# Gated recurrent cells on one NeuronCore: the steps that follow the cells, taken into the chunk sequence two chunks later

## The chip, the cores and the metric

One core of one Trainium2 chip runs the kernel. The metric is the device time of one execution in microseconds (us); less is better. The engines are TensorE (PE, with its weight loads PEld), VectorE (DVE), ScalarE (ACT), GpSimd (POOL) and SyncE (SP, which issues most DMAs).

## What is computed

A graph layer on 3327 nodes with 128 channels, followed by an attention block with routed experts. The change lies at the end of the graph layer, where two gated recurrent cells take the normalised state h, one with the neighbours' sum and one with the graph attention's output:

```python
def _gru_cell(x, hstate, Wih, Whh, bih, bhh):
    gi = x @ Wih.T + bih
    gh = hstate @ Whh.T + bhh
    ir, iz, inn = jnp.split(gi, 3, axis=1)
    hr, hz, hn = jnp.split(gh, 3, axis=1)
    r = jax.nn.sigmoid(ir + hr)
    z = jax.nn.sigmoid(iz + hz)
    n = jnp.tanh(inn + r * hn)
    return (1.0 - z) * n + z * hstate
...
edge_output = _gru_cell(node_support, h, edge_Wih, edge_Whh, edge_bih, edge_bhh)
...
node_output = _gru_cell(edge_support, h, node_Wih, node_Whh, node_bih, node_bhh)
return de[:, None] * edge_output + dn[:, None] * node_output
...
x = x + _L0_gnn_ref(...)
x = x + _L0_ffn_ref(_layernorm(x, axis=-1)[None], ...)
```

The diagonals `de` and `dn` are the same here, so the kernel adds the two cells and scales the sum once. The layer norm of the second line needs the mean and the variance of each new row of x.

## The kernel before

The nodes are padded to 3328 = 26 blocks of 128. The kernel is a row of programs, each a block of hand-written instruction lists, one for each engine, with semaphores between them; all engines meet at the end of a block. The program in question is `gru_program` (line 1185). It works on the transposed state (channels in partitions, nodes along the columns), in seven **chunks** of `QCH`: six of 4 blocks (512 columns) and a last one of 2 blocks (256 columns). A chunk has two **halves**, the edge cell (g = 0) and the node cell (g = 1), each with four of the eight PSUM banks.

For one half, PE multiplies the input and h by six 128x128 weights (`gates`, L1217 to L1220), ACT makes the two sigmoids (L1242), DVE the candidate's argument (L1269, L1272), ACT the tanh (L1246), and DVE mixes (L1277, L1280, and L1284 for the edge half; L1290 and L1294 for the node half, which ends with the sum of both cells in `OT`). Semaphores let PE run at most two halves ahead of DVE (`s_slot`), and ACT's buffers likewise (`s_gfree`). `chunk_loop` (L1317) runs the six full chunks as a loop of the hardware (`Fori`, L1320), on PE, ACT and DVE each, and the last chunk after it, written out.

When all chunks are done, a second pass over the chunks follows, here called the **tail**:

- PE turns `OT` back, block by block (L1228), into banks 0 and 1 by turns, a chunk as soon as DVE has freed its bank.
- DVE adds each block, times the diagonal, to the rows X of x and sums each row (L1301, with an accumulator read), then makes the chunk's negative means (L1305).
- ACT squares each block's rows about the mean and sums the squares into `spread` (L1253, with an accumulator read).

SP loads x into X at the start of the program. The next program, `qkv_program` (L1338), starts when all engines are through. Its ACT begins with a square root of `spread` (L1426), its DVE with the reciprocal of that (L1380).

Of the kernel before, what the change touches and what calls it, by code (L numbers as in the profile page):

```python
# [5 lines left out]
P = 128  # L6
N = 3327
NB = (N + P - 1) // P
NP = NB * P
C = 128  # L10
# [10 lines left out]
BANK = 512  # L21
# [31 lines left out]
QCH = [(4 * c, min(4, NB - 4 * c)) for c in range((NB + 3) // 4)]  # L53

ALU = mybir.AluOpType
ACT = mybir.ActivationFunctionType
# [5 lines left out]
ds = bass.ds  # L62
# [1122 lines left out]
def gru_program(nc, t, T):  # L1185

    NS, X, HTR, EST, OT = (T[k] for k in ("NS", "X", "HTR", "EST", "OT"))
    nk = len(QCH)
    with ExitStack() as ctx:
        sem = lambda name: ctx.enter_context(nc.semaphore(name))  # L1190
        tile = lambda name, shape: ctx.enter_context(nc.sbuf_tensor("u_" + name, shape, F32))
        ps = ctx.enter_context(nc.psum_tensor("u_ps", [P, 8, BANK], F32))
        wi, wh, bi, bh, brz = T["wi"], T["wh"], T["bi"], T["bh"], tile("brz", [P, 2, 3])
        rz, pre, cand, mix = (tile(n, [P, 2, 2 * BANK]) for n in ("rz", "pre", "cand", "mix"))
        s_in, s_brz, s_slot, s_mm, s_rz, s_pre, s_cand, s_mix, s_o, s_to, s_x2, s_gfree = map(
            sem, ("u_in", "u_brz", "u_slot", "u_mm", "u_rz", "u_pre", "u_cand",
                  "u_mix", "u_o", "u_to", "u_x2", "u_gfree"))
        s_mean = sem("u_mean")
        s_gw = T["s_gw"]
        block = ctx.enter_context(nc.Block())  # L1200

        @block.sync
        def _(sp):
            sp.dma_start(X, t["x"].rearrange("(b p) c -> p b c", p=P)).then_inc(s_in, 16)
            sp.wait_ge(s_in, 16)

        @block.tensor
        def _(pe):
            pe.wait_ge(s_gw, 16 * 8)

            def gates(c0, c, w):
                for g, src in enumerate((NS, EST)):
                    pe.wait_ge(s_slot, 2 * c + g + 1)
                    b = 4 * g
                    s, h = src[:, ds(c0, w)], HTR[:, ds(c0, w)]
                    for k in range(2):
                        pe.matmul(ps[:, b + k, 0:w], wi[:, g, k * C:(k + 1) * C], s, start=True, stop=False)  # L1217
                        pe.matmul(ps[:, b + k, 0:w], wh[:, g, k * C:(k + 1) * C], h, start=False, stop=True)
                    pe.matmul(ps[:, b + 2, 0:w], wi[:, g, 2 * C:3 * C], s, start=True, stop=True)
                    pe.matmul(ps[:, b + 3, 0:w], wh[:, g, 2 * C:3 * C], h, start=True,  # L1220
                              stop=True).then_inc(s_mm, 1)
            chunk_loop(pe, gates)
            for k, (b0, nb) in enumerate(QCH):
                pe.wait_ge(s_o, max(2 * nk - 1, 2 * k + 2))
                if k >= 2:
                    pe.wait_ge(s_x2, QCH[k - 2][0] + QCH[k - 2][1])
                for b in range(nb):
                    m = pe.transpose(ps[:, k % 2, b * P:(b + 1) * P], OT[:, (b0 + b) * P:(b0 + b + 1) * P],  # L1228
                                     T["eye"][:])
                m.then_inc(s_to, 1)  # L1230

        @block.scalar
        def _(a):
            a.wait_ge(s_brz, 1)

            def act(c0, c, w):
                for g in range(2):
                    b = 4 * g
                    a.wait_ge(s_mm, 2 * c + g + 1)
                    a.wait_ge(s_gfree, 2 * c + g + 1)  # L1240
                    for k in range(2):
                        i = a.activation(rz[:, g, k * BANK:k * BANK + w], ps[:, b + k, 0:w], ACT.Sigmoid,  # L1242
                                         bias=brz[:, g, k:k + 1])
                    i.then_inc(s_rz, 1)
                    a.wait_ge(s_pre, 4 * c + 2 * g + 2)
                    a.activation(cand[:, g, 0:w], pre[:, g, 0:w], ACT.Tanh,  # L1246
                                 bias=bi[:, g, 2:3]).then_inc(s_cand, 1)
            chunk_loop(a, act)
            for k, (b0, nb) in enumerate(QCH):
                a.wait_ge(s_mean, k + 1)  # L1250
                away = (mix, pre)[b0 // 16].rearrange("p g (b c) -> p (g b) c", c=C)
                for b in range(b0, b0 + nb):
                    a.activation(away[:, b % 16, :], X[:, b, :], ACT.Square,  # L1253
                                 bias=T["nmean"][:, b:b + 1], accum_out=T["spread"][:, b:b + 1])

        @block.vector
        def _(v):
            v.sem_inc(s_slot, 2)
            v.sem_inc(s_gfree, 2)
            v.wait_ge(s_gw, 16 * 8)  # L1260
            v.tensor_tensor(brz[:], bi[:], bh[:], ALU.add).then_inc(s_brz, 1)

            def cells(c0, c, w):
                for g in range(2):
                    b = 4 * g
                    m = 2 * c + g
                    v.wait_ge(s_rz, m + 1)

                    v.scalar_tensor_tensor(pre[:, g, 0:w], ps[:, b + 3, 0:w], bh[:, g, 2:3],  # L1269
                                           rz[:, g, 0:w], ALU.add, ALU.mult).then_inc(s_pre, 1)  # L1270
                    v.wait_ge(s_pre, 2 * m + 1)
                    v.tensor_tensor(pre[:, g, 0:w], pre[:, g, 0:w], ps[:, b + 2, 0:w],  # L1272
                                    ALU.add).then_inc(s_pre, 1)
                    v.wait_ge(s_pre, 2 * m + 2)
                    v.sem_inc(s_slot, 1)
                    v.wait_ge(s_cand, m + 1)
                    v.tensor_tensor(mix[:, g, 0:w], HTR[:, ds(c0, w)], cand[:, g, 0:w],  # L1277
                                    ALU.subtract).then_inc(s_mix, 1)
                    v.wait_ge(s_mix, 3 * m + 1)
                    v.tensor_tensor(mix[:, g, 0:w], mix[:, g, 0:w], rz[:, g, BANK:BANK + w],  # L1280
                                    ALU.mult).then_inc(s_mix, 1)
                    v.wait_ge(s_mix, 3 * m + 2)
                    if g == 0:
                        v.tensor_tensor(OT[:, ds(c0, w)], mix[:, g, 0:w], cand[:, g, 0:w],  # L1284
                                        ALU.add).then_inc(s_mix, 1)
                        v.wait_ge(s_mix, 3 * m + 3)
                        v.sem_inc(s_o, 1)
                        v.sem_inc(s_gfree, 1)
                    else:
                        v.tensor_tensor(mix[:, g, 0:w], mix[:, g, 0:w], cand[:, g, 0:w],  # L1290
                                        ALU.add).then_inc(s_mix, 1)
                        v.wait_ge(s_mix, 3 * m + 3)
                        v.sem_inc(s_gfree, 1)
                        v.tensor_tensor(OT[:, ds(c0, w)], OT[:, ds(c0, w)], mix[:, g, 0:w],  # L1294
                                        ALU.add).then_inc(s_o, 1)
            chunk_loop(v, cells)
            v.wait_ge(s_in, 16)
            for k, (b0, nb) in enumerate(QCH):
                v.wait_ge(s_to, k + 1)
                for b in range(b0, b0 + nb):  # L1300
                    v.scalar_tensor_tensor(X[:, b, :], ps[:, k % 2, (b - b0) * P:(b - b0 + 1) * P],  # L1301
                                           T["dcol"][:, b:b + 1], X[:, b, :], ALU.mult, ALU.add,
                                           accum_out=T["sums"][:, b:b + 1]).then_inc(s_x2, 1)
                v.wait_ge(s_x2, b0 + nb)
                v.tensor_scalar(T["nmean"][:, b0:b0 + nb], T["sums"][:, b0:b0 + nb], -1.0 / C, None,  # L1305
                                ALU.mult).then_inc(s_mean, 1)


def turned_to(engine, s_tr, s_out, ps, dst, scale):

    for k, (b0, nb) in enumerate(QCH):
        engine.wait_ge(s_tr, k + 1)
        engine.activation(dst[:, b0 * P:(b0 + nb) * P], ps[:, k % 2, 0:nb * P], ACT.Copy,
                          scale=scale).then_inc(s_out, 1)


def chunk_loop(engine, body):  # L1317

    full = NP // BANK
    with engine.Fori(0, full) as c:  # L1320
        body(c * BANK, c, BANK)
    body(full * BANK, full, NP - full * BANK)


def stack_parts(sp, T, g):
# [900 lines left out]
def build(nc, t, out):  # L2226

    with ExitStack() as ctx:
# [7 lines left out]
        with ExitStack() as graph:  # L2236
# [19 lines left out]
            with ExitStack() as c1:  # L2256
# [27 lines left out]
                with ExitStack() as c6:  # L2284
                    big = lambda name: c6.enter_context(nc.sbuf_tensor(name, [P, NP], F32))[:]
                    T["X"] = XR[:]
                    T["OT"] = big("OT")
                    gru_program(nc, t, T)
# [116 lines left out]
```

## Time and profile before

| | us |
|---|---|
| median of 3 runs | 1575.12 (1573.73 to 1575.2) |
| the profiled execution, its own time | 1577.1 |
| its span in the trace | 1575.3 |
| busy: PE, DVE, ACT | 1410.0, 1065.2, 658.0 |

The trace counts from the start of the span. `gru_program` works from about 761 to 850.5 us of it. "Busy" is the time in which an engine had an instruction in hand, over all stages; what one stage is worth is read from that stage's own rows. In the rows of the timeline, the bracket at the end says how long the engine was idle ahead of the row, and who ended that. PEclk is the granted clock of TensorE, as a share of its full 2.4 GHz.

### The profile page before, as it was taken

The page shows a single profiled execution, that of the slowest core. Times are in us where ns is not written, and L with a number is a line of the kernel's source. Part 1 is how long each engine was busy: PE and PEld are TensorE (multiplying, and loading weights), DVE is VectorE, ACT ScalarE, POOL GpSimd, SP SyncE. Part 2 cuts the span into 40 slices and gives each one's busy share as a digit, 9 for nine tenths or more (in the row PEclk, how much of TensorE's full clock was granted, in tenths as well). Part 3 has the DMA queues.
Part 4 walks back from the last instruction along what each step waited for, and adds up shares of the span by engine and source line. Part 5 has one row for each costly group of instructions (what it writes and reads, how often), then busy time and mean ns, then how long its engine had stood idle before and what let it go on. Part 6 is the DMA issues. An engine that isn't in the chain of part 4 may idle for free. (4 is left out here: it accounts for less than half of the span.)

```text
span 1575.3 us, 23212 instructions
## 1 busy us (share of the span) xinstructions
PE 1410.0 (90%) x9610; PEld 711.8 (45%) x9610; DVE 1065.2 (68%) x1525; ACT 658.0 (42%) x582; POOL 101.2 (6%) x109
## 2 busy tenths in 40 slices
PE   4899999699999999999895687898999999799992
PEld 4344448344444444444343333332333333477771
DVE  5565754788888888886376958778776765135653
ACT  3000001777677767775355212343434534443330
POOL 0000000000000000000000000000000003600366
PEclk9899999799999999999896859999999999999996
DMA  5577641422232232210102144000000002112233
GB/s 167 181 255 229 217 153 46 178 87 87 100 116 87 87 113 104 87 44 0 46 0 105 31 122 133 2 2 1 2 2 2 1 1 61 58 42 59 75 84 102
DMA packets 58588, 128.70 MB, mean 82 GB/s; under 512 B 6853, under 2 KB 43757, under 8 KB 54765
## 3 DMA queue, kind: packets, MB, share of 16 engines
q1 hardware_dynamic: 55149, 120.31, 23.2%
q0 software_dynamic: 3328, 6.82, 1.5%
q8 instruction: 80, 1.31, 0.3%
q14 instruction: 31, 0.25, 0.0%
HBM read 109.52 MB, written 13.76 MB: 78 GB/s over the span
## 5 line engine op out<-in xcount | busy, mean ns | idle before, releaser
L746 PE MATMUL m_G<-room,m_hw 128*128 128x512 f32 (+1 forms) x1092 | 442.4, 565 | 6.4 <-DVE room L688 6.4
L746 PEld LDWEIGHTS m_G<-room,m_hw 128*128 128x128 f32 x1092 | 208.5, 191 | 242.2 <-issue 225.6
L1739 DVE TENSOR_REDUCE t_pm<-t_M 128x1 f32<-128x512 f32 (+3 forms) x392 | 232.5, 631 | 99.9 <-PE t_M L1571 63.4
L1696 ACT ACTIVATE t_pt<-t_S 128x2048 f32<-128x2048 f32 (+1 forms) x98 | 166.5, 1699 | 271.1 <-PE t_S L1628 175.6
L1571 PE MATMUL t_M<-KA,QA 96*32 96x512 bf16 (+3 forms) x1568 | 139.4, 378 | 29.5 <-DVE t_pm L1739 24.5
L424 PE MATMUL a_ps<-a_at,H 128*128 128x512 f32 (+1 forms) x364 | 158.2, 587 | 1.6 <-ACT NS L413 0.9
L688 DVE TENSOR_TENSOR room<-room 128x3328 f32<-128x3328 f32 x42 | 150.8, 3619 | 7.0 <-ACT room L716 4.4
L682 DVE TENSOR_SCALAR room<-NM,Ecol 128x3328 f32<-128x3328 f32 x52 | 101.6, 1953 | 64.4 <-PE m_G L746 64.0
L1571 PEld LDWEIGHTS t_M<-KA,QA 96*32 96x32 bf16 x1568 | 39.0, 96 | 167.8 <-DVE t_pm L1739 144.1
L718 ACT ACTIVATE room<-room 128x3328 f32<-128x3328 f32 x26 | 77.4, 2977 | 80.6 <-DVE room L682 80.6
L1620 PE MATMUL t_S<-Q,K 32*128 32x512 f32 (+3 forms) x880 | 105.9, 561 | 2.2 <-ACT t_pt L1696 1.2
L424 PEld LDWEIGHTS a_ps<-a_at,H 128*128 128x128 f32 x364 | 69.2, 196 | 85.1 <-issue 82.7
L1648 PE MATMUL t_O<-t_pt,V 128*32 128x512 f32 (+3 forms) x880 | 95.9, 521 | 0.6 <-ACT t_rec L1689 0.5
L1656 PE MATMUL t_D<-t_pt,ones 128*32 128x512 f32 (+3 forms) x880 | 93.8, 511 | 0.0
L721 ACT ACTIVATE room<-NM,EcolN 128x3328 f32<-128x3328 f32 x26 | 80.0, 3077 | 15.1 <-PE m_G L746 15.1
L716 ACT ACTIVATE room<-room 128x3328 f32<-128x3328 f32 x26 | 77.4, 2977 | 20.5 <-DVE room L682 20.5
L1842 POOL DMA_INDIRECT xtable<-R,x_slot x52 | 50.5, 971 | 524.0 <-DVE x_slot L1936 508.8
L724 ACT ACTIVATE room<-room 128x3328 f32<-128x3328 f32 x26 | 77.4, 2979 | 0.8
L338 DVE TENSOR_SCALAR room<-a_at 128x1792 fp8e4<-128x1792 f32 (+1 forms) x52 | 53.4, 1026 | 33.4 <-DMA a_at<-in_adjT 32.4
L2045 DVE TENSOR_TENSOR e_hh<-e_sg,e_ps 128x341 f32<-128x341 f32 x66 | 33.7, 510 | 60.7 <-ACT e_sg L2112 51.1
L413 ACT COPY NS<-a_ps 128x512 f32<-128x512 f32 (+1 forms) x7 | 3.4, 567 | 169.9 <-PEq L486 111.8
L2112 ACT ACTIVATE e_sg<-e_ps 128x341 f32<-128x341 f32 x66 | 30.1, 457 | 89.9 <-PE e_ps L2182 89.8
(301 smaller groups left out, 1741.0 us busy)
## 6 DMA issues: line engine op xcount, KB each, us to landing
a_at<-in_adjT SPq DMA_DIRECT2D x26, 896.0 KB, 4.8
room<-in_adjT SPq DMA_DIRECT2D x14, 1664.0 KB, 6.7
a_at<-in_adjT SPq DMA_DIRECT2D x26, 768.0 KB, 4.4
XR<-in_adjT SPq DMA_DIRECT2D x6, 1664.0 KB, 7.0
H<-in_adjT SPq DMA_DIRECT2D x6, 1664.0 KB, 6.9
e_xt<-xtable SPq DMA_DIRECT2D x15, 256.0 KB, 3.1
ytable<-e_y SPq DMA_DIRECT2D x15, 256.0 KB, 2.4
q_cs<-in_rope SPq DMA_DIRECT2D x1, 3328.0 KB, 11.0
```

The lines of the kernel that those rows point to most:

```text
L424: m = pe.matmul(ps[:, a:a + w], H[:, b.row, :], at[:, b.slot, a:a + w], start=b.start, stop=False, skip_group_check=True)
L682: v.tensor_scalar(ys[n % NY], NM[:, h, :], Ecol[:, b * EROWS + h:b * EROWS + h + 1], 0.0, ALU.add, ALU.min).then_inc(s_z, 1)
L688: v.tensor_tensor(ys[n % NY], ys[n % NY], slots[b % NA], ALU.mult).then_inc(s_w, 1)
L716: a.activation(ys[n % NY], ys[n % NY], ACT.Exp).then_inc(s_y, 1)
L721: a.activation(ys[(n + 2) % NY], NM[:, 2, :], ACT.Relu, scale=-1.0, bias=EcolN[:, b * EROWS + 2:b * EROWS + 3]).then_inc(s_relu, 1)
L746: m = pe.matmul(G[:, k, 0:w], hw[:, b % 2, h * C:(h + 1) * C], ys[n % NY][:, c0:c0 + w], start=(n == 0), stop=(n == HEADS * NB - 1), skip_ ...
L1571: m = pe.matmul(bank[r:r + HD, 0:w], QA[0:STACK, h, q + r:q + r + HD], KA[0:STACK, h // REP, kc * BANK:kc * BANK + w], start=True, stop=no ...
L1620: pe.matmul(S[:, h, j * w + col:(j + 1) * w], K32[r, kb * P:(kb + 1) * P], Q32[r, q0 + col:q0 + w], start=j == 0, stop=False, skip_group_c ...
L1648: pe.matmul(O[r, col:w], V[:, kb, g:g + HD], pt[:, n % 2, h, j * w + col:(j + 1) * w], start=n == first[c], stop=False, skip_group_check=T ...
L1656: m = pe.matmul(D[HD * h:HD * (h + 1), col:w], T["ones"][:, 0:HD], pt[:, n % 2, h, j * w + col:(j + 1) * w], start=n == first[c], stop=Fal ...
L1696: a.activation(pt[:, n % 2, :, col:w], S[:, :, col:w], ACT.Exp, scale=float(HD) ** -0.5).then_inc(s_e, 1)
L1739: v.tensor_reduce(pm[:, kc, h, s:s + 1], bank[:, 0:w], AX, ALU.max).then_inc(s_mr, 1)
```

## The change

The hardware loop is gone: all seven chunks are written out, on PE, ACT and DVE. The tail's three steps for chunk k now stand in the text of chunk k + 2:

- On PE, `turn(c - 2)` stands between the edge half's and the node half's matmuls, and writes into the last bank of the node half (bank 7). The last matmul of that half, which writes the same bank, now waits until DVE has read the turned blocks (`s_x2`).
- On DVE, `updated(c - 2)` stands ahead of the edge half of chunk c.
- On ACT, `squares(c - 2)` stands behind the tanh of the node half of chunk c.
- For the last two chunks the three steps stand behind everything else, with banks 0 and 1.

The squares' unused results get a buffer of their own, `away`. The matmuls, the sigmoids and the rest of the arithmetic are the same, and so is their order.

```diff
-            def gates(c0, c, w):
+            def turn(k, bank):
+
+                b0, nb = QCH[k]
+                pe.wait_ge(s_o, 2 * k + 2)
+                for b in range(nb):
+                    m = pe.transpose(ps[:, bank, b * P:(b + 1) * P], OT[:, (b0 + b) * P:(b0 + b + 1) * P],
+                                     T["eye"][:])
+                m.then_inc(s_to, 1)
+
+            for c, (b0, nb) in enumerate(QCH):
+                c0, w = b0 * P, nb * P
                 for g, src in enumerate((NS, EST)):
                     pe.wait_ge(s_slot, 2 * c + g + 1)
                     b = 4 * g
...
+                    if g and c >= 2:
+                        turn(c - 2, b + 3)
...
+                    if g and c >= 2:
+                        pe.wait_ge(s_x2, 4 * (c - 1))
                     pe.matmul(ps[:, b + 3, 0:w], wh[:, g, 2 * C:3 * C], h, start=True,
                               stop=True).then_inc(s_mm, 1)
-            chunk_loop(pe, gates)
-            for k, (b0, nb) in enumerate(QCH):
-                pe.wait_ge(s_o, max(2 * nk - 1, 2 * k + 2))
...
+            pe.wait_ge(s_slot, 2 * nk + 1)
+            turn(nk - 2, 0)
+            turn(nk - 1, 1)
...
+            def squares(k):
+
+                b0, nb = QCH[k]
+                a.wait_ge(s_mean, k + 1)
+                for b in range(b0, b0 + nb):
+                    a.activation(away[:, b, :], X[:, b, :], ACT.Square,
+                                 bias=T["nmean"][:, b:b + 1], accum_out=T["spread"][:, b:b + 1])
...
+                if c >= 2:
+                    squares(c - 2)
+            squares(nk - 2)
+            squares(nk - 1)
...
+            def updated(k, bank):
+
+                b0, nb = QCH[k]
+                v.wait_ge(s_to, k + 1)
+                for b in range(b0, b0 + nb):
+                    v.scalar_tensor_tensor(X[:, b, :], ps[:, bank, (b - b0) * P:(b - b0 + 1) * P],
+                                           T["dcol"][:, b:b + 1], X[:, b, :], ALU.mult, ALU.add,
+                                           accum_out=T["sums"][:, b:b + 1]).then_inc(s_x2, 1)
+                v.wait_ge(s_x2, b0 + nb)
+                v.tensor_scalar(T["nmean"][:, b0:b0 + nb], T["sums"][:, b0:b0 + nb], -1.0 / C, None,
+                                ALU.mult).then_inc(s_mean, 1)
+
+            for c, (first, some) in enumerate(QCH):
+                c0, w = first * P, some * P
+                if c >= 2:
+                    if c == 2:
+                        v.wait_ge(s_in, 16)
+                    updated(c - 2, 7)
...
+            updated(nk - 2, 0)
+            updated(nk - 1, 1)
```

**DVE, where the updates of X stand.** Names: `u_mix` and `u_pre` are the buffers of a half's mix and candidate argument, `u_ps` the PSUM banks, `XR` is X, `nmean` holds the negative means. Before, the end of the last chunk and the first update:

```order
L1280 TENSOR_TENSOR u_mix<-u_mix,u_rz 128x256
L1290 TENSOR_TENSOR u_mix<-u_mix,u_cand 128x256
L1294 TENSOR_TENSOR OT<-OT,u_mix 128x256
L1301 SCALAR_TENSOR_TENSOR XR,sums<-u_ps,dcol,XR 128x128 x4
L1305 TENSOR_SCALAR nmean<-sums 128x4
L1301 SCALAR_TENSOR_TENSOR XR,sums<-u_ps,dcol,XR 128x128 x4
```

Now, between chunk 1 and chunk 2:

```order
L1312 TENSOR_TENSOR u_mix<-u_mix,u_rz 128x512
L1322 TENSOR_TENSOR u_mix<-u_mix,u_cand 128x512
L1326 TENSOR_TENSOR OT<-OT,u_mix 128x512
L1283 SCALAR_TENSOR_TENSOR XR,sums<-u_ps,dcol,XR 128x128 x4
L1287 TENSOR_SCALAR nmean<-sums 128x4
L1301 SCALAR_TENSOR_TENSOR u_pre<-u_ps,u_bh,u_rz 128x512
L1304 TENSOR_TENSOR u_pre<-u_pre,u_ps 128x512
```

The update of chunk 0 stands between the last step of chunk 1 and the first of chunk 2, and so on up to chunk 6; only those of chunks 5 and 6 are left behind the cells.

**PE, where OT is turned back.** `NS` and `E` are the inputs of the edge and the node half, `HT` is h, `eye` the identity. Before, all 26 blocks behind the last matmuls:

```order
L1217 MATMUL u_ps<-E,u_wi 128x256
L1218 MATMUL u_ps<-HT,u_wh 128x256
L1219 MATMUL u_ps<-E,u_wi 128x256
L1220 MATMUL u_ps<-HT,u_wh 128x256
L1228 MATMUL u_ps<-eye,OT 128x128 x26
```

Now, in chunk 2 (and likewise in 3 to 6):

```order
L1232 MATMUL u_ps<-NS,u_wi 128x512
L1235 MATMUL u_ps<-HT,u_wh 128x512
L1217 MATMUL u_ps<-eye,OT 128x128 x4
L1230 MATMUL u_ps<-E,u_wi 128x512
L1231 MATMUL u_ps<-HT,u_wh 128x512
```

Four transposes stand between the two halves of a chunk; six are left behind the last half.

**ACT, where the squares stand.** `u_rz` holds a half's two gates, `u_cand` its candidate. Before, from the end of the loop body to the squares of all blocks (the loop body begins with `L1242 ACT_TABLE_LOAD`):

```order
L1320 COMPARE_AND_BRANCH
L1242 ACTIVATE u_rz<-u_ps,u_brz 128x256 x2
L1246 ACTIVATE u_cand<-u_pre,u_bi 128x256
L1242 ACTIVATE u_rz<-u_ps,u_brz 128x256 x2
L1246 ACTIVATE u_cand<-u_pre,u_bi 128x256
L1253 ACTIVATE u_mix,spread<-XR,nmean 128x128 x16
L1253 ACTIVATE u_pre,spread<-XR,nmean 128x128 x10
```

Now, at the end of chunk 2 and the start of chunk 3:

```order
L1260 ACTIVATE u_rz<-u_ps,u_brz 128x512 x2
L1264 ACTIVATE u_cand<-u_pre,u_bi 128x512
L1250 ACTIVATE u_away,spread<-XR,nmean 128x128 x4
L1260 ACTIVATE u_rz<-u_ps,u_brz 128x512 x2
L1264 ACTIVATE u_cand<-u_pre,u_bi 128x512
```

Four squares stand between two chunks, and no table load is among them: the written-out program has one, ahead of its first sigmoid.

## Rows read from the trace of the kernel before

**Rows 1.** The page's first line.
```profile
span 1575.3 us, 23212 instructions
```
**Rows 2.** Windows: one loop chunk, the loop's last period, the last chunk's cells, the tail.
```profile
core 0: us, PE busy (x) PEld busy (x) DVE busy (x) ACT busy (x) POOL busy (x), PEclk, DMA share, GB/s
781.04:791.34 10.30, 10.30 (x25) 4.56 (x24) 7.63 (x12) 5.26 (x7) 0.00 (x0) 1.00 0.00 0
822.24:832.54 10.30, 9.25 (x33) 5.81 (x31) 7.63 (x12) 3.44 (x6) 0.00 (x0) 1.00 0.01 2
832.54:838.99 6.45, 1.97 (x8) 1.57 (x8) 4.70 (x13) 1.74 (x4) 0.00 (x0) 0.70 0.00 0
838.99:850.50 11.51, 5.00 (x18) 3.14 (x18) 8.26 (x60) 10.11 (x52) 0.00 (x0) 0.50 0.00 1
```
**Rows 3.** Timeline, DVE, chunk 1 in the loop and the start of chunk 2.
```profile
start us, us, engine line op out<-in xcount [idle before <-releaser]
781.04 0.74 DVE L1269 SCALAR_TENSOR_TENSOR u_pre<-u_ps,u_bh,u_rz 128x512 f32<-128x512 f32 x1
...
783.41 0.69 DVE L1277 TENSOR_TENSOR u_mix<-HT,u_cand 128x512 f32<-128x512 f32 x1 [0.90 <-ACT u_cand L1246]
...
784.95 0.69 DVE L1284 TENSOR_TENSOR OT<-u_mix,u_cand 128x512 f32 x1
786.18 0.75 DVE L1269 SCALAR_TENSOR_TENSOR u_pre<-u_ps,u_bh,u_rz 128x512 f32<-128x512 f32 x1 [0.54 <-ACT u_rz L1242]
...
790.73 0.69 DVE L1294 TENSOR_TENSOR OT<-OT,u_mix 128x512 f32 x1
791.34 0.74 DVE L1269 SCALAR_TENSOR_TENSOR u_pre<-u_ps,u_bh,u_rz 128x512 f32<-128x512 f32 x1
```
**Rows 4.** Timeline, DVE, the written-out last chunk and the tail's first update.
```profile
832.54 0.48 DVE L1269 SCALAR_TENSOR_TENSOR u_pre<-u_ps,u_bh,u_rz 128x256 f32<-128x256 f32 x1
...
834.05 0.42 DVE L1277 TENSOR_TENSOR u_mix<-HT,u_cand 128x256 f32<-128x256 f32 x1 [0.57 <-ACT u_cand L1246]
...
834.97 0.43 DVE L1284 TENSOR_TENSOR OT<-u_mix,u_cand 128x256 f32<-128x256 f32 x1
835.64 0.48 DVE L1269 SCALAR_TENSOR_TENSOR u_pre<-u_ps,u_bh,u_rz 128x256 f32<-128x256 f32 x1 [0.25 <-DVE OT L1284]
...
838.99 0.34 DVE L1301 SCALAR_TENSOR_TENSOR XR<-u_ps,dcol,XR 128x128 f32<-128x128 f32 x1
...
840.19 0.17 DVE L1305 TENSOR_SCALAR nmean<-sums 128x4 f32<-128x4 f32 x1
840.27 0.34 DVE L1301 SCALAR_TENSOR_TENSOR XR<-u_ps,dcol,XR 128x128 f32<-128x128 f32 x1
```
**Rows 5.** Timeline, ACT, in the loop, the last chunk, the tail and the next program.
```profile
782.54 0.72 ACT L1246 ACTIVATE u_cand<-u_pre,u_bi 128x512 f32<-128x512 f32 x1 [1.55 <-DVE u_pre L1272]
...
788.43 1.28 ACT L1242 ACT_TABLE_LOAD   x1
790.03 1.27 ACT L1242 ACTIVATE u_rz<-u_ps,u_brz 128x512 f32<-128x512 f32 x2 [0.32 <-PE u_ps L1220]
...
833.51 0.51 ACT L1246 ACTIVATE u_cand<-u_pre,u_bi 128x256 f32<-128x256 f32 x1 [3.17 <-DVE u_pre L1272]
...
836.61 0.51 ACT L1246 ACTIVATE u_cand<-u_pre,u_bi 128x256 f32<-128x256 f32 x1 [1.87 <-DVE u_pre L1272]
840.39 0.40 ACT L1253 ACTIVATE u_mix<-XR,nmean 128x128 f32<-128x128 f32 x1 [3.27 <-DVE nmean L1305]
...
850.31 0.19 ACT L1253 ACTIVATION_READ_ACCUMULATOR u_pre<-XR,nmean 128x1 f32 x1
851.24 1.28 ACT L1426 ACT_TABLE_LOAD   x1 [0.74 <-PEq L2321]
```
**Rows 6.** Timeline, PE, four transposes in the tail and four in the next program.
```profile
840.30 1.09 PE L1228 MATMUL u_ps<-eye,OT 128*128 128x128 f32 x4 [2.83 <-DVE XR L1301]
...
860.03 0.63 PE L1181 MATMUL q_ps<-eye,R 128*128 128x128 f32 x4 [0.39 <-DVE R L1390]
```
**Rows 7.** Timeline, DVE, the next program's wait for the masks.
```profile
865.96 0.23 DVE L1396 CAST cmask<-q_masks 128x128 bf16<-128x128 f32 x1 [4.40 <-DMA q_masks<-in_masks]
```

More of the change, by code:

```diff
@@ L1193, in gru_program @@
         wi, wh, bi, bh, brz = T["wi"], T["wh"], T["bi"], T["bh"], tile("brz", [P, 2, 3])
+        away = tile("away", [P, NB, C])
         rz, pre, cand, mix = (tile(n, [P, 2, 2 * BANK]) for n in ("rz", "pre", "cand", "mix"))
@@ L1214, in gates @@
                     b = 4 * g
-                    s, h = src[:, ds(c0, w)], HTR[:, ds(c0, w)]
+                    s, h = src[:, c0:c0 + w], HTR[:, c0:c0 + w]
+                    if g and c >= 2:
+                        turn(c - 2, b + 3)
                     for k in range(2):
@@ L1219, in gates @@
                     pe.matmul(ps[:, b + 2, 0:w], wi[:, g, 2 * C:3 * C], s, start=True, stop=True)
+                    if g and c >= 2:
+                        pe.wait_ge(s_x2, 4 * (c - 1))
                     pe.matmul(ps[:, b + 3, 0:w], wh[:, g, 2 * C:3 * C], h, start=True,
                               stop=True).then_inc(s_mm, 1)
-            chunk_loop(pe, gates)
-            for k, (b0, nb) in enumerate(QCH):
-                pe.wait_ge(s_o, max(2 * nk - 1, 2 * k + 2))
[L1225 to L1230, printed above, removed]
+            pe.wait_ge(s_slot, 2 * nk + 1)
+            turn(nk - 2, 0)
+            turn(nk - 1, 1)
         @block.scalar
@@ L1234, in _ @@
             a.wait_ge(s_brz, 1)
-            def act(c0, c, w):
+            def squares(k):
[4 more added lines that the diff above has]
+                                 bias=T["nmean"][:, b:b + 1], accum_out=T["spread"][:, b:b + 1])
+            for c, (b0, nb) in enumerate(QCH):
+                w = nb * P
                 for g in range(2):
@@ L1247, in act @@
                                  bias=bi[:, g, 2:3]).then_inc(s_cand, 1)
[L1248 to L1254, printed above, removed]
+                if c >= 2:
+                    squares(c - 2)
+            squares(nk - 2)
+            squares(nk - 1)
         @block.vector
@@ L1261, in _ @@
             v.tensor_tensor(brz[:], bi[:], bh[:], ALU.add).then_inc(s_brz, 1)
-            def cells(c0, c, w):
+            def updated(k, bank):
[14 more added lines that the diff above has]
+                    updated(c - 2, 7)
                 for g in range(2):
@@ L1295, in cells @@
                                         ALU.add).then_inc(s_o, 1)
[L1296 to L1306, printed above, removed]
+            updated(nk - 2, 0)
+            updated(nk - 1, 1)
 def turned_to(engine, s_tr, s_out, ps, dst, scale):
@@ L1314, in turned_to @@
                           scale=scale).then_inc(s_out, 1)
[L1317 to L1322, printed above, removed]
 def stack_parts(sp, T, g):
```

## The prediction

> **What bounds the kernel now.** I read the page's first line for the size of the whole [rows 1], then windows over the stage that the change touches, cut where a chunk or a step ends [rows 2], then the timelines of DVE, ACT and PE at those cuts. The stage has three regimes, and the reader should see them in the windows. In the loop a chunk takes 10.30 us and PE is busy for all of it at the full clock, DVE for 7.63 and ACT for 5.26: PE bounds. In the last chunk PE has 1.97 us of work in 6.45 and DVE 4.70: DVE's chain bounds. In the tail, 11.51 us, ACT is busy for 10.11 and PE's clock stands at half. So the tail's bound is ACT's 26 squares, which start at 840.39 and end at 850.50 [rows 5]; DVE starts its updates at 838.99 [rows 4] and is ahead of them. The next program waits for the last square: its first ACT instruction comes 0.74 us after it [rows 5].
>
> The change spreads this tail over the chunks. The question is what room there is. PE has none. DVE, by busy time, has 2.7 us of 10.30, but most of that is not room: it waits for the tanh twice, as its own next step needs it. What can be filled is the 0.54 us in which it waits for PE's next half by way of the sigmoid (786.18) [rows 3]. So the moved work must lengthen each chunk; the gain is the tail's length less that.
>
> **DVE, part by part.** From the node half's start at 786.18 to where the next chunk starts, 791.34, it needs 5.16 us with no wait for PE [rows 3]; this stays. The edge half runs from 781.04 to 784.95 + 0.69 = 785.64, 4.60 us [rows 3]. In it the loop's register steps show: after the tanh (782.54 + 0.72 = 783.26 [rows 5]) the mix starts 0.15 us late, and 783.41 to 784.95 holds 1.54 us for two steps of 0.69, 0.16 over. In the written-out last chunk the same gaps are 0.03 (tanh 833.51 + 0.51 = 834.02 [rows 5], mix at 834.05) and 0.92 less two steps of 0.42, 0.08 [rows 4]. Written out, the edge half is thus 4.60 - 0.12 - 0.08 = 4.40 us. Between the halves 0.24 us is the least (834.97 + 0.43 = 835.40 to 835.64 [rows 4]). The added update of four blocks is 838.99 to 840.27, 1.28 us with its accumulator reads and the means, start to start [rows 4]. A chunk on DVE alone: 4.40 + 0.24 + 5.16 + 1.28 = **11.08 us**.
>
> **PE, part by part.** The added four transposes took 1.09 us at the half clock and 0.63 at the full one, end to end [rows 6]; these are the two bounds. I take 0.63, as PE works at the full clock throughout the loop [rows 2]. A chunk on PE is 10.30 + 0.63 = 10.93 us, under DVE's 11.08, so **DVE becomes the bound** of the chunks from chunk 2 on, PE by a little behind it. At 1.09 it would be 11.39 on PE, 0.31 a chunk more.
>
> Waits added: DVE's first update waits for X (loaded at the stage's start; DMA share is 0.00 in the window from 781.04 [rows 2]) and for the turned blocks. PE ends the edge half of chunk 2 just before its sigmoid at 790.03 [rows 5], so the turn is through by 790.7 and DVE, which comes at 791.34, doesn't wait. Behind PE's turn are five sixths of the node half, 4.3 us, before it needs bank 7 again, and the update is over at 792.62: no wait. Only in chunk 6, with its half-size matmuls, PE waits there some 2 us for the update of chunk 4; the sigmoid behind it is needed 3.10 us later (832.54 to 835.64 [rows 4]), so this is hidden.
>
> **ACT.** Its squares of a chunk take 4 x 0.389 = 1.56 us (10.11 us over 26 [rows 5]). With a chunk starting on DVE at S, the node half starts at S + 4.64, its tanh begins 1.51 later (782.54 less 781.04 gives 1.50) and ends at S + 6.9, the squares at S + 8.4, the next sigmoids, 1.27 us, at S + 9.7; DVE wants them at S + 11.08. They cost nothing, covered by 1.4 us; without that cover 1.56 a chunk. The loop's table loads go (1.28 us each [rows 5]), worth nothing: each ended before the matmuls that its sigmoid waited for, 788.43 + 1.28 = 789.71 against 790.03.
>
> Here a rule stands against the change. The tail has its squares right behind the last tanh, 836.61, with no table load ahead of 840.39 [rows 5]; so sigmoid, tanh and square share what is loaded, and I charge nothing. The Trainium skill (ScalarE: Activation LUTs, "Table sets: the hidden batching unit") says to batch activations by table set, as each change of set is paid; were squares of another set, the sum would lose two loads a chunk, as worked out under the rivals. The trace has no load at that border, so by the row the rule has nothing to charge here.
>
> **The sum.** Chunks 0 and 1 stay bound by PE. The first update starts at 791.34, chunk 2 at 792.62. Four chunks of 11.08 bring chunk 6 to 836.94; it started at 832.54, so 4.40 us later. Chunk 6 itself keeps its 6.45 us [rows 2], and its end and the update of chunk 5 stand at 843.39. That update's means are done 1.20 + 0.17 us later, at 844.76 [rows 4], ACT's squares of chunk 5 start 0.03 after (840.36 to 840.39 before), and six are left in place of 26: 6 x 0.389 = 2.33 us, to 847.12. PE's last turn and the last update of two blocks fit under the first four squares. Before, the end was 850.50. In one line: the tail gives back 11.51 - 3.73 = 7.78, the chunks take 4.40. **Gain 3.38 us, 0.21%.** What follows moves along: the next program's own long wait, 4.40 us for its masks [rows 7], is for a transfer that this program itself issues after 850.5.
>
> The profiled execution took 1577.1 us, its span being 1575.3 [rows 1]; so 1573.7 would come of it. It lay 2.0 us above the median of the runs shown, so I subtract from the median: 1575.12 - 3.38 = **1571.7 us**.
>
> **Bounds.** From above on the time: PE's transposes at 1.09, four chunks of 0.31, gain 2.1 us, 1573.0. From below: if DVE's other waits swallowed the updates whole, PE alone would bound and four chunks would cost 4 x 0.63 = 2.52 instead of 4.40, a gain of 5.26, 1569.9; nothing in the rows shows such a place, as the tanh waits stand inside a half. The three runs shown lie 1.5 us apart.
>
> **Rivals.**
> - **A, the forecast**: 1571.0 to 1572.6. Chance 0.70.
> - **B, more is swallowed**: DVE and PE both near 10.9, or the ends meet better; gain 4.1 to 5.3, 1569.9 to 1571.0. For it: the loop's ISA and register steps go from PE, DVE and ACT alike. Against: PE's row shows no gap to close. 0.10.
> - **C, PE bounds**: transposes slower than 0.63 between matmuls, or waits for bank 7; 1572.6 to 1573.9. For it: the half-clock row. Against: the clock in the loop is 1.00. 0.11.
> - **D, it does nothing**: the end of the stage is hidden behind something that doesn't move. The masks' wait [rows 7] is the only candidate; it goes with the block. 1575.1. 0.05.
> - **E, slower**: the ring PE, DVE, PE. DVE's update stands ahead of the cells and waits for the turn, which stands on PE behind six matmuls and a slot wait that DVE itself releases. If turned blocks come later than DVE does, the cells of the whole chunk and, by the slots, the next matmuls slip. It decides once the turn ends over 0.6 us later than I put it; to come out slower by over 0.2% each of the five updates must lose (3.38 + 3.15) / 5 = 1.3 us, so the turn must be 1.9 us late. Then 1578.3 or more. Against: PE leads, and gains 0.15 a chunk. 0.03.
> - **F, table loads**: two of 1.28 us for each set of squares would put the next sigmoids at S + 12.3 for 11.08, 1.2 late in four chunks; with one load ahead of the last squares it loses 4.8 + 1.3, and the sum is 2.7 us slower, 1577.8. The batching rule of the Trainium skill (same page) would give this. Against: the written-out program has a single load in its ACT order. 0.01.
>
> **How the numbers follow.** A measurement of this kernel can tell about 0.2%, 3.15 us, from no change, and my sum is just beyond that. Of A's 0.70, 0.43 lies beyond it; with B faster is 0.53. A's rest with C and D makes 0.43 for within 0.2%. E and F make 0.04. The likeliest time is A's 1571.7. The range for 8 in 10 takes in A, most of C and most of B with the runs' scatter: 1569.7 to 1573.9.
>
> **What would show it.** Right: DVE's starts of chunks 2 to 6 about 11.1 apart, with no wait ahead of the first update step; PE with small waits for slots; one table load in the stage; 1.56 us of squares between chunks, none ahead of a late sigmoid; some 3.7 us from the start of chunk 5's update to the last square. Wrong: idle time of DVE ahead of the updates that PE ends (E), a period over 11.3 with PE at no idle (C), or a stage shorter by 3.4 us with the total unmoved (D).

## The result, and the profile after

Twelve runs of the changed kernel have a median of 1572.43 us, twelve of the kernel before 1576.89 us (the three shown ahead lay at 1575.12). The ratio is 0.9976 with a 95% interval of 0.9964 to 0.9987: faster by 0.24%, some 3.8 us with 2.0 to 5.7 for the interval. The forecast was 1571.7 us and a gain of 3.38; the measured time lies 0.7 us above the forecast one, as the twelve runs of the kernel before have a median 1.8 us above that of the three from which the forecast subtracts.

Single executions of one kernel lie several us apart, so the trace is read from border to border of the stage: from the first copy of E at the end of the program before to the end of the last square. Before, that is 754.30 to 850.50, 96.20 us. After, 750.41 to 843.15 + 0.19 = 843.34, **92.93 us**, 3.27 less. These are ACT's rows of the changed kernel (timeline: start, length, engine, line, operation, in brackets the idle time ahead and who ended it):

```profile
750.41 2.05 ACT L727 COPY E<-m_G 128x512 f32<-128x512 f32 x4 [16.24 <-PE m_G L746]
765.23 1.28 ACT L1260 ACT_TABLE_LOAD   x1 [12.77 <-PE u_ps L1235]
766.52 1.26 ACT L1260 ACTIVATE u_rz<-u_ps,u_brz 128x512 f32<-128x512 f32 x2
...
796.95 0.19 ACT L1250 ACTIVATION_READ_ACCUMULATOR u_away<-XR,nmean 128x1 f32 x1
797.04 1.25 ACT L1260 ACTIVATE u_rz<-u_ps,u_brz 128x512 f32<-128x512 f32 x2
...
840.92 0.40 ACT L1250 ACTIVATE u_away<-XR,nmean 128x128 f32<-128x128 f32 x1 [1.74 <-DVE nmean L1287]
...
843.15 0.19 ACT L1250 ACTIVATION_READ_ACCUMULATOR u_away<-XR,nmean 128x1 f32 x1
844.08 1.28 ACT L1441 ACT_TABLE_LOAD   x1 [0.74 <-PEq L2336]
```

Six squares are left behind the means of chunk 5, where 26 stood behind those of chunk 0 [rows 5]; the next program starts 0.74 us behind the last one, as before. The sigmoids behind a set of squares end at 797.04 + 1.25 = 798.29.

DVE, at its first cell step, where chunk 1 ends, the first update stands and chunk 2 runs, and at the start of chunk 6 and of the tail:

```profile
767.82 0.75 DVE L1301 SCALAR_TENSOR_TENSOR u_pre<-u_ps,u_bh,u_rz 128x512 f32<-128x512 f32 x1 [10.45 <-ACT u_rz L1260]
...
786.84 0.69 DVE L1326 TENSOR_TENSOR OT<-OT,u_mix 128x512 f32<-128x512 f32 x1
787.45 0.35 DVE L1283 SCALAR_TENSOR_TENSOR XR<-u_ps,dcol,XR 128x128 f32<-128x128 f32 x1
...
788.65 0.17 DVE L1287 TENSOR_SCALAR nmean<-sums 128x4 f32<-128x4 f32 x1
788.73 0.74 DVE L1301 SCALAR_TENSOR_TENSOR u_pre<-u_ps,u_bh,u_rz 128x512 f32<-128x512 f32 x1
...
793.37 0.75 DVE L1301 SCALAR_TENSOR_TENSOR u_pre<-u_ps,u_bh,u_rz 128x512 f32<-128x512 f32 x1 [0.24 <-DVE OT L1316]
...
798.53 0.34 DVE L1283 SCALAR_TENSOR_TENSOR XR<-u_ps,dcol,XR 128x128 f32<-128x128 f32 x1
...
799.81 0.74 DVE L1301 SCALAR_TENSOR_TENSOR u_pre<-u_ps,u_bh,u_rz 128x512 f32<-128x512 f32 x1
...
833.06 0.48 DVE L1301 SCALAR_TENSOR_TENSOR u_pre<-u_ps,u_bh,u_rz 128x256 f32<-128x256 f32 x1
...
839.51 0.34 DVE L1283 SCALAR_TENSOR_TENSOR XR<-u_ps,dcol,XR 128x128 f32<-128x128 f32 x1
```

From start to start the update takes 1.28 us, the edge half with its gap 4.64 and the node half 5.16, and no step waits for PE: the 0.54 us of [rows 3] has become the bare gap of 0.24. The windows over a full chunk, the last full one, the last chunk and the tail:

```profile
core 0: us, PE busy (x) PEld busy (x) DVE busy (x) ACT busy (x) POOL busy (x), PEclk, DMA share, GB/s
799.81:810.89 11.08, 11.08 (x30) 5.11 (x29) 8.87 (x21) 5.39 (x14) 0.00 (x0) 1.00 0.00 0
821.98:833.06 11.08, 7.31 (x31) 4.85 (x29) 8.87 (x21) 4.85 (x14) 0.00 (x0) 1.00 0.01 1
833.06:839.51 6.45, 1.76 (x6) 0.96 (x6) 4.70 (x12) 3.28 (x12) 0.00 (x0) 0.58 0.01 1
839.51:843.34 3.83, 0.69 (x2) 0.29 (x2) 2.04 (x15) 2.42 (x12) 0.00 (x0) 0.50 0.00 0
```

Against [rows 2], a chunk has gone from 10.30 to 11.08 us, the last chunk has stayed at 6.45, the tail has gone from 11.51 to 3.83. PE's row still reads as busy throughout a chunk; as it runs ahead of DVE it only stops at the end, in the window from 821.98. What it has to do shows in its own timeline:

```profile
785.59 0.60 PE L1217 MATMUL u_ps<-eye,OT 128*128 128x128 f32 x4
786.03 1.02 PE L1230 MATMUL u_ps<-E,u_wi 128*128 128x512 f32 x2
...
796.33 0.60 PE L1217 MATMUL u_ps<-eye,OT 128*128 128x128 f32 x4
...
828.21 0.66 PE L1217 MATMUL u_ps<-eye,OT 128*128 128x128 f32 x4 [1.79 <-DVEq L1307]
...
833.01 0.70 PE L1235 MATMUL u_ps<-HT,u_wh 128*128 128x256 f32 x2 [1.98 <-DVE XR L1283]
```

Four transposes put off the next matmul by 0.44 us, from 785.59 to 786.03, and one set of them follows the other 10.74 us later (796.33), which is 10.30 + 0.44: PE's own time for a chunk. PE waits for bank 7 only in chunk 6, for 1.98 us, and there it has waited 1.79 us for a free slot ahead of its turn (L1307 is where DVE frees one).

The same borders in the kernel before are 791.34, 832.54, 838.99 [rows 3, 4] and these, from ACT and DVE:

```profile
754.30 2.05 ACT L727 COPY E<-m_G 128x512 f32<-128x512 f32 x4 [16.24 <-PE m_G L746]
761.41 1.28 ACT L1242 ACT_TABLE_LOAD   x1 [5.06 <-DVE u_brz L1261]
769.43 1.27 ACT L1242 ACTIVATE u_rz<-u_ps,u_brz 128x512 f32<-128x512 f32 x2 [6.73 <-PE u_ps L1220]
770.73 0.75 DVE L1269 SCALAR_TENSOR_TENSOR u_pre<-u_ps,u_bh,u_rz 128x512 f32<-128x512 f32 x1 [9.56 <-ACT u_rz L1242]
```

Border by border, before and after in us:

| piece | before | after | difference |
|---|---|---|---|
| first copy of E to DVE's first cell step | 16.43 | 17.41 | +0.98 |
| to the start of chunk 2's cells | 20.61 | 20.91 | +0.30 |
| chunks 2 to 5 | 41.20 | 44.33 | +3.13 |
| chunk 6 | 6.45 | 6.45 | 0 |
| tail | 11.51 | 3.83 | -7.68 |
| sum | 96.20 | 92.93 | -3.27 |

### The profile page after: what moved, and what is told of

It is laid out like the page before. It is cut to its first block and busy times, and to the rows that moved or that the text cites. A ratio compares the mean times of both kernels' runs of the same rounds, so it can differ in the third digit from the quotient of the medians.

```text
span 1570.6 us, 23032 instructions
## 1 busy us (share of the span) xinstructions
PE 1409.4 (90%) x9610; PEld 710.1 (45%) x9610; DVE 1065.6 (68%) x1525; ACT 650.9 (41%) x577; POOL 101.2 (6%) x109
## 3 DMA queue, kind: packets, MB, share of 16 engines
q8 instruction: 80, 1.31, 0.3%
```

## The experiments

Theory: the gain is the tail's length that comes free, less what DVE's chain grows by in each chunk. The rivals: writing the loop out is the gain; PE, not DVE, is the new bound; the squares or their table are on the path. All kernels are variants of the changed one, save the first and the second last. Those from e2 to e6, and e9, ran once each, so their stage in the trace is what counts, not their time. The table has each one's stage, with what lies ahead of it and behind it in the trace; "period" is the mean distance of the cells' starts over chunks 2 to 6 (for the first experiment over chunks 3 to 6).

| kernel | ahead of the stage | stage | behind it | period |
|---|---|---|---|---|
| before | 754.30 | 96.20 | 724.80 | 10.30 |
| changed | 750.41 | 92.93 | 727.26 | 11.08 |
| e1_written_out | 751.53 | 96.11 | 724.36 | 10.30 |
| e2_squares_late | 752.65 | 97.54 | 723.41 | 11.08 |
| e3_turn_twice | 750.17 | 93.12 | 723.11 | 11.09 |
| e4_update_twice | 752.71 | 99.91 | 727.68 | 12.17 |
| e5_squares_twice | 750.73 | 93.44 | 724.03 | 11.13 |
| e6_table_ahead | 749.53 | 92.67 | 724.20 | 11.08 |
| e7_sum_on_pool | 751.68 | 91.01 | 723.11 | 10.72 |
| e8_pool_and_table | 751.51 | 90.88 | 723.41 | 10.72 |
| e9_other_table | 750.10 | 98.22 | 723.98 | 12.42 |
| e10_before_again | 750.15 | 96.06 | 725.29 | 10.30 |
| e11_best_again | 751.09 | 90.18 | 722.83 | 10.72 |

**Writing out alone.**

```diff
-    full = NP // BANK
-    with engine.Fori(0, full) as c:
-        body(c * BANK, c, BANK)
-    body(full * BANK, full, NP - full * BANK)
+    for c, (b0, nb) in enumerate(QCH):
+        body(b0 * P, c, nb * P)
```

> The kernel before with its seven chunks written out and the tail left where it was. The stage is measured from the first copy of E in the program before to the end of the last square: 96.2 us in the kernel before (754.30 to 850.50), 92.9 in the changed one (750.41 to 843.34). Theory (the gain is the tail, less what DVE adds to a chunk): the chunks stay bound by PE at 10.30 us, the tail stays 11.5 us, the stage is 96.0 to 96.6 us, no change of the time. Rival (writing out, with its register steps and table loads gone, is the gain): stage 93 us, time lower by 0.2%.

Stage 96.11 us, period 10.30, ratio 0.9997 (0.9985 to 1.0009). The rival falls: the hardware loop's end, its register steps and its table loads were hidden. DVE's starts of chunks 0 to 2 lie 9.82 and 9.81 us apart in this kernel (769.20, 779.02, 788.83), until PE holds it again: that is, within 0.02, DVE's chain without the register steps, 4.40 + 0.24 + 5.16, to which the update adds its 1.28.

**The squares late.**

```diff
-                if c >= 2:
-                    squares(c - 2)
-            squares(nk - 2)
-            squares(nk - 1)
+            for k in range(nk):
+                squares(k)
```

> The changed kernel with ACT's squares of all chunks behind the last tanh; the turns and DVE's updates stay between the chunks. Theory: the tail was bound by ACT's squares, so 20 of them more stand behind the last tanh: from 837.55 on the changed kernel's clock 26 x 0.389 = 10.1 us, ending at 847.7 in place of 843.3; the stage is 97.2 us, 1 us longer than in the kernel before, with the chunks at 11.08 still. Rival (the gain comes from DVE's updates, the squares' place doesn't matter): stage 93 us.

Stage 97.54 us with a period of 11.08. The windows of this kernel over its last chunk and its tail:

```profile
835.62:842.07 6.45, 1.47 (x6) 0.68 (x6) 4.70 (x13) 3.62 (x15) 0.00 (x0) 0.61 0.00 0
842.07:850.19 8.12, 0.69 (x2) 0.29 (x2) 2.02 (x15) 8.12 (x43) 0.00 (x0) 0.50 0.00 1
```

ACT is busy for all of the tail's 8.12 us, DVE for 2.02. The turns and updates alone, spread, would have made the stage 1.3 us longer than before; it is the squares' place between the chunks that turns this into a gain, and there they cost nothing. The 0.3 us over the expected 97.2 lie ahead of DVE's first step (17.72 against 17.41 us from the copy of E).

**PE's added work twice.**

```diff
-                for b in range(nb):
+                for b in [*range(nb), *range(nb)]:
                     m = pe.transpose(ps[:, bank, b * P:(b + 1) * P], OT[:, (b0 + b) * P:(b0 + b + 1) * P],
                                      T["eye"][:])
```

> The changed kernel with every transposition of OT made twice, into the same place. Theory (DVE bounds the chunks, at 11.08 us against PE's 10.30 + 0.44): PE comes to 10.30 + 0.88 = 11.18, a little over DVE's; a chunk takes 11.1 to 11.2 us, the stage 93.0 to 93.5. Rival (PE bounds): 0.44 more in each of chunks 2 to 6, a chunk 11.5 us, the stage 95 us.

Stage 93.12 us, period 11.09. The eight transposes took PE 1.04 us end to end:

```profile
796.70 1.04 PE L1217 MATMUL u_ps<-eye,OT 128*128 128x128 f32 x8
...
807.88 1.04 PE L1217 MATMUL u_ps<-eye,OT 128*128 128x128 f32 x8
```

The rival would have had 0.44 more a chunk. In the changed kernel PE is no bound, and has 0.34 us of room in a chunk (11.08 less 10.30 + 0.44). Here PE needs 11.18 a chunk (796.70 to 807.88), 0.10 over DVE's; yet the mean period grew by 0.01 only, as the tenths come out of PE's lead over DVE: its wait for a slot in chunk 6 has shrunk from 1.79 to 0.33 us. In a longer row of chunks the lead would run out; no run shows that.

**DVE's added work twice.**

```diff
...
                 for b in range(b0, b0 + nb):
+                    v.scalar_tensor_tensor(idle[:, b, :], ps[:, bank, (b - b0) * P:(b - b0 + 1) * P],
+                                           T["dcol"][:, b:b + 1], X[:, b, :], ALU.mult, ALU.add,
+                                           accum_out=isum[:, b:b + 1])
+                for b in range(b0, b0 + nb):
                     v.scalar_tensor_tensor(X[:, b, :], ps[:, bank, (b - b0) * P:(b - b0 + 1) * P],
```

> The changed kernel with each of DVE's updates made a second time into a buffer that nothing reads. Theory (DVE bounds): four steps of 0.27 us more in each of five chunks and 1.08 ahead of the squares of chunk 5, a chunk 12.16 us, the stage 92.9 + 6 x 1.08 = 99.4 us. Rival (PE bounds, or DVE's waits swallow it): the stage under 96 us.

Stage 99.91 us, period 12.17: the 1.08 us of four more steps are paid in full, chunk by chunk. The 0.5 us over the expected 99.4 lie ahead of DVE's first step (17.87 against 17.41 us from the copy of E), where PE's clock rises. DVE bounds.

**ACT's added work twice.**

```diff
+                for b in range(b0, b0 + nb if k < nk - 2 else b0):
+                    a.activation(idle[:, b, :], X[:, b, :], ACT.Square,
+                                 bias=T["nmean"][:, b:b + 1], accum_out=isum[:, b:b + 1])
                 for b in range(b0, b0 + nb):
                     a.activation(away[:, b, :], X[:, b, :], ACT.Square,
```

> The changed kernel with the squares between the chunks made twice (those of chunks 5 and 6 once), the second ones into buffers that nothing reads. Theory: ACT's next sigmoids end 1.5 us before DVE wants them (798.29 against 799.81 in the changed kernel), so 1.54 us more a chunk is just covered: stage 92.9 to 93.3 us. Rival (the squares lie on the path): 1.54 in each of four or five chunks, stage 99 to 100.6 us.

Stage 93.44 us, period 11.13, 0.05 over: the 1.54 us use up the cover of 1.5 and hardly go beyond it. Of the 0.51 us that the stage is longer than in the changed kernel, 0.33 lie ahead of DVE's first step (17.74 against 17.41), 0.18 in the chunks. The squares are hidden, with nothing to spare once doubled.

**The table ahead of the first matmuls.**

```diff
             a.wait_ge(s_brz, 1)
+            a.activation(warm[:], brz[:], ACT.Sigmoid)
...
```

> The changed kernel with a sigmoid of 6 columns, whose result nothing reads, ahead of the first chunk, so that the table is loaded while PE works. In the changed kernel the load stands behind the first half's matmuls (765.23) and the first sigmoid at 766.52. Theory: DVE catches up most of the 1.28 us in chunks 0 and 1, where PE bounds, so the first update starts 21.95 us after the first half's matmuls in place of 22.25: stage 92.6 us. Rivals: all of it stays on the path, 91.6 us; none, 92.9.

Stage 92.67 us. ACT's rows of this kernel:

```profile
755.65 1.28 ACT L1245 ACT_TABLE_LOAD   x1 [4.07 <-issue]
756.95 0.21 ACT L1245 ACTIVATE u_warm<-u_brz 128x6 f32<-128x6 f32 x1
764.41 1.26 ACT L1262 ACTIVATE u_rz<-u_ps,u_brz 128x512 f32<-128x512 f32 x2 [7.25 <-PE u_ps L1236]
```

and the first step of DVE's first update:

```profile
786.32 0.35 DVE L1285 SCALAR_TENSOR_TENSOR XR<-u_ps,dcol,XR 128x128 f32<-128x128 f32 x1
```

From the first half's matmuls (764.41) to the first update it takes 21.91 us, against 765.23 to 787.45 = 22.22 in the changed kernel. So 0.3 of the 1.28 us were left on the path, as the theory had it. Single as these runs are, the distance hardly varies: e2, e3, e4, e5 and e9, with the load where the changed kernel has it, show 22.21 to 22.22 as well, and the two profiles of the kernel before 21.91 and 21.92 to the start of chunk 2.

**One of DVE's steps on POOL.**

```diff
+        @block.gpsimd
+        def _(g):
+            for c, (b0, nb) in enumerate(QCH[:-1]):
+                cols = slice(b0 * P, (b0 + nb) * P)
+                g.wait_ge(s_mix, 6 * c + 6)
+                g.tensor_tensor(OT[:, cols], OT[:, cols], mix[:, 1, 0:nb * P], ALU.add).then_inc(s_sum, 1)
...
-                pe.wait_ge(s_o, 2 * k + 2)
+                pe.wait_ge(s_sum, k + 1)
...
+                    if g:
+                        v.wait_ge(s_sum, c)
                     v.tensor_tensor(mix[:, g, 0:w], HTR[:, ds(c0, w)], cand[:, g, 0:w],
...
-                        v.tensor_tensor(OT[:, ds(c0, w)], OT[:, ds(c0, w)], mix[:, g, 0:w],
-                                        ALU.add).then_inc(s_o, 1)
+                        if c == nk - 1:
+                            v.tensor_tensor(OT[:, ds(c0, w)], OT[:, ds(c0, w)], mix[:, g, 0:w],
+                                            ALU.add).then_inc(s_sum, 1)
```

> The changed kernel with the sum of both cells (OT + mix, 128x512, last step of a node half) on POOL in chunks 0 to 5. Theory (DVE bounds at 11.08): DVE loses 0.69 + 0.15 us a chunk and comes to 10.24, so PE bounds with 10.74: a chunk 10.75, the stage 91.4 to 91.8 us, 0.1% less time than the changed kernel. POOL has nothing else here; how long it takes for this step no row shows, but it has a chunk for it. Rival (PE bounds already): no change, 92.9. Rival (POOL and DVE hinder one another in SBUF): DVE's steps grow while POOL works, and the stage is as long as before or longer.

Stage 91.01 us, period 10.72, ratio to the kernel before 0.9963 (0.9948 to 0.9977). With 0.84 us less on DVE the period falls by 0.36 only, to about PE's 10.74, which is the theory's second bound. The stage is 0.4 us under the expected range: chunks 0 and 1, where DVE catches up behind the table load, take 0.87 us less as well (20.04 us from DVE's first step to the start of chunk 2's cells, against 20.91).

**Both together.** The two edits above in one kernel.

> The changed kernel with the table loaded ahead and the sum of both cells on POOL in chunks 0 to 5, together. Theory: a chunk 10.75 us, bound by PE, the table load off the path: stage 91.1 to 91.5 us, the time 0.3% under the kernel before. Rival (POOL and DVE hinder one another): stage 93 us or more, and no better than the changed kernel.

Stage 90.88 us, 0.2 under the expected range, ratio to the kernel before 0.9943 (0.9929 to 0.9956), where 0.3% less was expected. POOL's step, and DVE around it:

```profile
820.03 1.27 POOL L1278 TENSOR_TENSOR OT<-OT,u_mix 128x512 f32<-128x512 f32 x1 [9.47 <-DVE u_mix L1333]
```
```profile
815.55 0.75 DVE L1310 SCALAR_TENSOR_TENSOR u_pre<-u_ps,u_bh,u_rz 128x512 f32<-128x512 f32 x1 [0.50 <-ACT u_rz L1262]
...
820.10 0.35 DVE L1292 SCALAR_TENSOR_TENSOR XR<-u_ps,dcol,XR 128x128 f32<-128x128 f32 x1
820.38 0.08 DVE L1292 DVE_READ_ACCUMULATOR XR<-u_ps,dcol,XR 128x1 f32 x1
820.53 0.35 DVE L1292 SCALAR_TENSOR_TENSOR XR<-u_ps,dcol,XR 128x128 f32<-128x128 f32 x1
```

DVE waits for the sigmoids again (0.50 us), and those for PE: PE bounds once more. Beside POOL's step DVE's keep their 0.35 us, with one gap of 0.15 between the first two.

**Another table between the sigmoids.**

```diff
                 a.wait_ge(s_mean, k + 1)
+                if k < nk - 2:
+                    a.activation(other[:], T["eps"][:, 0:1], ACT.Sqrt)
```

> The changed kernel with a square root of one column, whose result nothing reads, ahead of each of the first five sets of squares: it asks for another table, so two loads more stand in each of those sets that a sigmoid follows. Theory (ACT has 1.5 us of cover in a chunk): 2 x 1.28 + 0.25 = 2.8 us more, 1.3 late in each of chunks 3 to 6: stage 98 us; that is what the rule on table sets would have cost. Rival (ACT's loads are hidden, as the loop's were): 92.9.

Stage 98.22 us, period 12.42. ACT's rows around one set of squares:

```profile
807.78 1.28 ACT L1251 ACT_TABLE_LOAD   x1
809.07 0.20 ACT L1251 ACTIVATE u_other<-eps 128x1 f32<-128x1 f32 x1
...
810.63 0.18 ACT L1253 ACTIVATION_READ_ACCUMULATOR u_away<-XR,nmean 128x1 f32 x1
810.82 1.28 ACT L1263 ACT_TABLE_LOAD   x1
812.12 1.26 ACT L1263 ACTIVATE u_rz<-u_ps,u_brz 128x512 f32<-128x512 f32 x2
```

Two loads a chunk put the stage 2.0 us over the kernel before: the change would have lost. The rule of the Trainium skill weighed ahead ("Table sets: the hidden batching unit" in ScalarE: Activation LUTs) holds for the square root, whose two loads put the stage 5.3 us over that of the changed kernel; there is no such border between tanh and square, as the one load in the changed kernel's stage shows. The same page ("What ACT_TABLE_LOAD costs") puts a switch at about 2.66 us, with a drain beside the load; here the rows show 1.31 us from the end of the last accumulator read (810.63 + 0.18 = 810.81) to the sigmoid at 812.12, and the measurement decides.

**The kernel before against itself, and the best one again.** Unchanged kernels.

> The kernel before, unchanged, measured against itself: how far two sets of runs of one kernel lie apart, and how long its stage and the parts ahead of it and behind it are in a second profile. Theory (differences outside the stage are scatter of single executions): stage 96.2 within 0.5 us, ratio 1.000 within 0.002, the part up to the first copy of E anywhere in the 749.5 to 754.3 us that the profiles have shown, the part behind the last square in 723.1 to 727.7. Rival (the changed kernels are also shorter outside the stage): the first part at 754 again.

> The kernel with the table ahead and the sum on POOL once more, on the chip that measures the kernel before against itself. Its stage is 5.3 us shorter than in the kernel before (90.88 against 96.20), yet its runs came out 9 us under those of the kernel before, 6.9 at the least by the interval. Theory (scatter between sets of runs): ratio 0.9966, 5.3 us, within 0.0015, and a stage of 90.9 within 0.5. Rival (something outside the stage became shorter as well): 0.9943 again.

The kernel before against itself gave 1.0007 (0.9995 to 1.0019), a stage of 96.06, and 750.15 us ahead of it, where the first profile had 754.30. The best kernel gave 0.9959 (0.9945 to 0.9973), 6.5 us, and a stage of 90.18. Its stage is 5.3 to 6.0 us shorter than before, which lies inside this second interval, though under the first one's 6.9. The expected 90.9 was missed by 0.7 us, all of it ahead of DVE's first step (15.66 us from the copy of E, against 16.37 in e8). The rival's 0.9943 lies just outside the second interval, so the first surplus did not come back in full; whether some tenths of a microsecond were gained outside the stage too stays open, as what lies behind it varies from 722.83 to 727.68 us from profile to profile.

## Why the prediction was right, and where its steps missed

- **The bound of the tail, ACT's squares**: right. Left late, they alone undo the gain (e2).
- **DVE becomes the bound, 11.08 us a chunk**: right, 11.08 in the trace to the hundredth. Doubling DVE's part costs all of it, doubling PE's or ACT's next to nothing (e4, e3, e5). The register steps' 0.20 us, read off the written-out last chunk, were needed for that number, and e1 shows them gone (9.82).
- **PE's transposes, 0.63 us**: the term was mis-sized. End to end they take 0.60, but the next matmul starts 0.44 after the first of them, so PE's chunk is 10.74, not 10.93. It had no weight in the sum, as DVE stood above both.
- **PE's waits**: right for bank 7: none in chunks 2 to 5, 1.98 us in chunk 6 (some 2 were forecast), hidden. The 1.79 us for a slot in chunk 6 were not forecast at that length, and are hidden too.
- **ACT's cover of 1.4 us**: 1.52 in the trace (798.29 to 799.81).
- **Table loads worth nothing**: this step missed a part. Five of the six do go for nothing, but the one that is left was taken for hidden as well. In the loop it stood ahead of the wait for the matmuls (at 761.41, the sigmoid at 769.43, in the kernel before); written out, it stands behind that wait, at 765.23, and put off the first sigmoid by 1.28 us. Chunks 0 and 1 win most of it back, as DVE can go faster there than PE; e6 shows 0.3 us left.
- **The tail's length after**: 3.83 against 3.73. The six squares were counted at their mean distance, without the 0.1 us of the last accumulator read.
- **The sum**: 3.38 forecast, 3.27 in the trace. The table's +0.98 ahead of the first cell step is the load's 1.28 less 0.3 by which the first half's matmuls were through sooner (765.23 - 750.41 = 14.82 for 769.43 - 754.30 = 15.13); they begin at PE's half clock (granted clock 0.50 from 757.16 to 762.42, 1.00 behind it), and this piece lies between 14.36 and 15.28 us in the thirteen profiles. So the 0.3 us that the load left on the path, which the sum did not have, were made up by matmuls that were 0.3 sooner in this one profile: that the sum came within 0.11 us is in part luck.
- **Nothing hidden behind the masks' wait**: right. The wait is 4.44 us after the change against 4.40, and begins as much earlier as the block ends.

Rival A came to be. B to F did not, and e9 shows that F's price was real: 5.3 us for two loads a chunk, where F had 4.8 for them.

## What to carry to other kernels

A closing pass can be moved into a loop for its whole length only as far as the engine that bounds the pass has cover in the loop (here ACT, 1.5 us a chunk). What the other engines of the pass add to the loop's bound is to be subtracted, and the number that decides is the chain of the engine that comes next in line, counted step by step with its waits, not its busy share. Where an engine's chain has taken over as the bound by 0.34 us a chunk, moving a step of 0.84 us to an idle engine brought 0.36 a chunk, as the old bound then holds again. After writing a loop out, look where the table load has come to stand.

## What the runs showed of the hardware

- Where the table load stood decided what it cost: behind the wait of the first sigmoid it put that sigmoid off by 1.28 us (0.3 left at the first update), ahead of it (e6, and the kernel before) by nothing. In e9 a load, the square root behind it and the load back took 1.28, 0.20 and 1.28 us with gaps of 0.01 to 0.02.
- The add of two 128x512 tiles in SBUF took POOL 1.27 us and DVE 0.69. The Trainium skill (GPSIMD Engine Reference, "Engine selection") has POOL about twice as slow for two inputs; 1.27 to 0.69 is 1.84, which agrees.
- Four transposes of 128x128 in a stream of matmuls at the full clock put off the next matmul by 0.44 us. From the start of the first to the end of the last, four took 0.60 there, 0.63 in the next program and 1.09 at half the clock [rows 6].
